# Graph-attention heads taken in pairs on the two column halves of TensorE, with the output transposed and the ELU moved into the stage

**Profile.** One profiled execution on the slowest core, in us unless ns is written; L12 is line 12 of the kernel. 1 busy time (PEld: TensorE's weight loads), 2 busy tenths in 40 slices (PEclk: granted clock), 3 DMA queues, 4 the chain that ended last, 5 costly groups with the idle time before them and its releaser, 6 DMA issues.

```text
span 1028.3 us, 16475 instructions
## 1 busy us (share of the span) xinstructions
PE 938.6 (91%) x6107; PEld 634.6 (62%) x6107; DVE 754.3 (73%) x1434; ACT 410.0 (40%) x408; POOL 90.5 (9%) x57
## 2 busy tenths in 40 slices
PE   2887679999999977999999999999999899999994
PEld 1332234444454536999999999999454566556541
DVE  5699985541555459999999999996689457677674
ACT  4932111311112115777777777777532131211210
POOL 0137530000000025000000000000000000000000
PEclk9998989899999996999999999999999999999996
DMA  9613212000421122000000000000000001112110
GB/s 371 260 65 130 84 56 80 23 0 1 149 82 59 49 104 75 29 1 29 29 2 28 27 0 27 0 0 22 33 1 0 1 28 48 65 37 74 38 48 16
DMA packets 17355, 55.83 MB, mean 54 GB/s; under 512 B 2123, under 2 KB 3019, under 8 KB 17310
## 3 DMA queue, kind: packets, MB, share of 16 engines
q1 hardware_dynamic: 17310, 55.22, 14.8%
HBM read 51.35 MB, written 3.87 MB: 54 GB/s over the span
## 4 chain that ended last, share of the span: by engine, by line
PE 75%; DVE 14%; issue 6%; ACT 3%; DMA 1%; DVEq 0%; POOL 0%
PE ps L1340 21%; PE ps L1268 19%; PE ps L1221 16%; PE ps L1353 10%; PE ps L1383 2%; DVE r_at L799 2%; ACT r_at L491 1%; PE ps L1484 1%; PE ps L1236 1%; DVE r_x L815 1%; PE ps L1199 1%; DVE bns L810 1%; DVE rv L722 1%; PE ps L1406 1%; DVE pre L827 1%
## 5 line engine op out<-in xcount | busy, mean ns | idle before, releaser
L1340 PE MATMUL ps<-r_s,r_st 128*128 (+1 forms) x1936 | 228.1, 274 | 0.0
L1340 PEld LDWEIGHTS ps<-r_s,r_st 128*128 128x128 f32 x1936 | 225.5, 194 | 0.0
L985 DVE SCALAR_TENSOR_TENSOR r_at<-r_at,es_pair 128x1354 f32<-128x1354 f32 x88 | 147.1, 1672 | 9.8 <-ACT r_at L590 3.9
L578 ACT ACTIVATE r_st<-ps 128x1408 f32<-128x1408 f32 x88 | 118.3, 1345 | 81.3 <-PE ps L1353 81.3
L988 DVE CUSTOM_DVE_ANT_0 r_at<-r_at,r_s 128x1354 f32<-128x1354 f32 x88 | 140.6, 1597 | 3.8
L1268 PE MATMUL ps<-r_y,r_s 128*128 (+3 forms) x924 | 107.1, 277 | 0.8 <-DVE r_s L1100 0.8
L1268 PEld LDWEIGHTS ps<-r_y,r_s 128*128 128x128 f16 x924 | 69.0, 98 | 38.1 <-DVE r_s L1100 1.0
L1268 PE MATMUL ps<-r_at 128*128 128x512 f16 x363 | 82.6, 387 | 3.1 <-DVE r_at L1130 3.1
L1210 PE MATMUL ps<-r_xs,r_at 128*128 128x512 f16 x242 | 61.5, 417 | 24.6 <-DVE pre L827 18.4
L1221 PE MATMUL ps<-r_xs,r_s 128*128 128x512 f16 x363 | 81.3, 388 | 1.8 <-DVE r_xs L848 1.8
L1221 PE MATMUL ps<-r_y,r_at 128*128 128x512 f16 x363 | 80.0, 379 | 0.0
(11 more groups left out here) (224 smaller groups left out, 1097.9 us busy)
## 6 DMA issues: line engine op xcount, KB each, us to landing
r_st<-in_adj_dram SPq DMA_DIRECT2D x22, 677.0 KB, 3.9
r_s<-in_adjT_dram SPq DMA_DIRECT2D x3, 2112.0 KB, 19.4
r_at<-e_dst_rows SPq DMA_DIRECT2D x8, 677.0 KB, 3.8
r_st<-in_adj_dram SPq DMA_DIRECT2D x6, 704.0 KB, 4.0
r_xs<-in_adj_dram SPq DMA_DIRECT2D x5, 704.0 KB, 4.0
r_y<-in_xT_dram SPq DMA_DIRECT2D x4, 704.0 KB, 8.3
r_x<-in_x_dram SPq DMA_DIRECT2D x1, 2816.0 KB, 27.6
out_dram<-r_x SPq DMA_DIRECT2D x10, 256.0 KB
```

Source lines behind the costliest of these rows:

```text
L578: nc.scalar.activation(PT[:, s % 2, :], ps[:, b:b + 3, :].rearrange("p b i -> p (b i)")[:, 0:NP], ACT.Copy).then_inc(pt_ready, 1)
L985: ch(v.scalar_tensor_tensor(out=G[:, b, :], in0=drow[:, hh, 0, :], scalar=es_pair[:, s:s + 1], in1=drow[:, hh, 1, :], op0=ALU.add, op1=ALU ...
L1340: last = mm(ps[:, bank, c0:c0 + HW], PT[:, s % 2, bass.ts(j, P)], Wh[:, j, bass.ts(h, 1), :].rearrange("p h d -> p (h d)"), start=(j == 0) ...
```

**Timings so far.**

| | before |
|---|---|
| median of 3 runs | 1028.61 us (1026.54 to 1042.37) |
| profiled execution, its span | 1028.3 us |
| TensorE busy | 938.6 us, 91% |
| TensorE weight load busy | 634.6 us, 62% |
| VectorE busy | 754.3 us, 73% |
| ScalarE busy | 410.0 us, 40% |
| mean granted TensorE clock | 0.968 |
| clock granted between 560 and 740 us | 1.00 |

**Computes.**

```python
Wh = jnp.einsum('nf,hfd->hnd', x, W)              # 8 heads, 64 features each
e_src = jnp.einsum('hnd,hd->hn', Wh, a1)
e_dst = jnp.einsum('hnd,hd->hn', Wh, a2)
e = jax.nn.leaky_relu(e_src[:, :, None] + e_dst[:, None, :], 0.2)
e = jnp.where(adj[None] > 0, e, NEG)
att = jax.nn.softmax(e, axis=-1)
h = jnp.einsum('hnm,hmd->hnd', att, Wh)
h = jax.nn.elu(h)
enc = jnp.transpose(h, (1, 0, 2)).reshape(x.shape[0], -1)
out = jax.nn.relu(enc @ W1.T + b1)                # 512 -> 256
out = jax.nn.relu(out @ W2.T + b2)                # 256 -> 128
out = jax.nn.relu(out @ W3.T + b3)                # 128 -> 256
out = out @ W4.T + b4                             # 256 -> 512
```

**Modification.**

- Two heads with the same tile form a step of a pair, 44 in all. Both are turned, both are copied out of PSUM, and then one product takes both.
- In the product the 128 x 64 features of one head are stationary and the 128 x 128 probabilities are moving. Head 0 of the pair writes partitions 0 to 63 of the output, head 1 partitions 64 to 127, and the two alternate for each of the 11 blocks. The output stands transposed, features on partitions, as the MLP wants it.
- TensorE no longer runs one step behind: its order is turn 2u, turn 2u + 1, product u. ScalarE's order is both exponentials, both copies.
- The row sums come from the exponential's accumulator. Their inverses are turned, stored to DRAM and loaded back spread over 64 partitions each. Output, inverse, normalisation and ELU are done per group of 4, 4 and 3 tiles of a pair (12 groups) inside the stage, some steps later.
- The transposes of `enc`, their copies and the ELU after the last head are gone; the MLP reads the groups directly.
- Loops over pairs of heads are unrolled. The row of `e_dst` and its leaky copy lie in separate buffers.

The core of the diff (of the removed lines only the product and the transposes are shown):

```diff
+        SPANS = [(0, 4), (4, 8), (8, T)]
+        GS = len(SPANS)
+        NG = HP * GS
+        def span(g):
+            t0, t1 = SPANS[g % GS]
+            return g // GS, t0, t1 - t0
...
+            def spread_inverse(g):
+                hp, t0, nt = span(g)
+                i, w = t0 * P, nt * P
+                sp.wait_ge(inv_taken, g + 1)
+                for c in range(2):
+                    sp.dma_start(inv_dram[2 * hp + c, i:i + w].rearrange("(t i) -> t i", t=nt),
+                                 inv_row[c * nt:(c + 1) * nt, g % 2, :]).then_inc(inv_stored, 16)
+                sp.wait_ge(inv_stored, 32 * (g + 1))
+                if g >= 2:
+                    sp.wait_ge(enc_norm, g - 1)
+                for c in range(2):
+                    sp.dma_start(inv_bc[c * HD:(c + 1) * HD, g % 2, 0:w],
+                                 inv_dram[2 * hp + c, i:i + w].partition_broadcast(HD)).then_inc(ld_inv[g % 2], 16)
+            for g in range(NG):
+                if g % GS == GS - 1 and g // GS + 2 < HP:
+                    sp.wait_ge(d_used, 2 * (g // GS + 1))
+                    load_d(g // GS + 2)
+                spread_inverse(g)
...
+            def soft_heads(n, h, t):
+                act.wait_ge(g_ready, n + 1)
+                if n >= 2:
+                    act.wait_ge(pt_ps, n - 1)
+                nc.scalar.activation(PR[n % 2][:, 0:N], G[:, n % 2, :], ACT.Exp, scale=-1.0,
+                                     bias=nmax[:, n % 2:n % 2 + 1],
+                                     accum_out=p_sum[:, h, t:t + 1]).then_inc(p_ready, 1)
+            def take_pt(n, u):
                 act.wait_ge(pt_ps, n + 1)
...
+                if u:
+                    act.wait_ge(o_done, u)
+                b = 3 * (n % 2)
+                nc.scalar.activation(PT[:, n % 2, :], ps[:, b:b + 3, :].rearrange("p b i -> p (b i)")[:, 0:NP],
                                      ACT.Copy).then_inc(pt_ready, 1)
+            def take_out(g):
+                hp, t0, nt = span(g)
+                act.wait_ge(o_done, hp * T + t0 + nt)
+                nc.scalar.activation(encT[:, hp, t0 * P:(t0 + nt) * P], ps[:, 6 + g % 2, 0:nt * P],
+                                     ACT.Copy).then_inc(enc_out, 1)
+            def take_inverse(g):
+                hp, t0, nt = span(g)
+                act.wait_ge(inv_ps, g + 1)
+                if g >= 2:
+                    act.wait_ge(inv_stored, 32 * (g - 1))
+                nc.scalar.activation(inv_row[0:2 * nt, g % 2, :], ps[0:2 * nt, 6 + g % 2, 0:P],
+                                     ACT.Copy).then_inc(inv_taken, 1)
+            def elu_exp(g):
+                hp, t0, nt = span(g)
+                e = elu_t[g % 2][:, 0:nt * P]
+                act.wait_ge(enc_norm, g + 1)
+                if g >= 2:
+                    act.wait_ge(elu_done, g - 1)
+                nc.scalar.activation(e, encT[:, hp, t0 * P:(t0 + nt) * P], ACT.Exp).then_inc(elu_e, 1)
+                act.wait_ge(elu_e, g + 1)
+                nc.scalar.activation(e, e, ACT.Relu, scale=-1.0, bias=ones[:, 0:1]).then_inc(elu_r, 1)
...
+            act.wait_ge(wh_ps, T)
+            for u in range(HP * T):
+                hp, t = divmod(u, T)
+                soft_heads(2 * u, 2 * hp, t)
+                soft_heads(2 * u + 1, 2 * hp + 1, t)
+                if ended(u - 1) is not None:
+                    take_out(ended(u - 1))
+                take_pt(2 * u, u)
+                take_pt(2 * u + 1, u)
+                if ended(u - 1) is not None:
+                    take_inverse(ended(u - 1))
+                if ended(u - 3) is not None:
+                    elu_exp(ended(u - 3))
...
+            take_out(NG - 1)
+            take_inverse(NG - 1)
             relu1(0)
...
+            elu_exp(NG - 1)
...
+            ch = Chain(dve, dve_g)
+            def scores(n, h, t):
+                hp, c = divmod(h, 2)
+                d = drow[:, hp % 2, c, :]
+                if t == 0:
+                    dve.wait_ge(ld_d[hp % 2][c], 16 * (hp // 2 + 1))
+                    ch(v.tensor_scalar(drow_leak[:, c, :], d, LEAK, None, ALU.mult))
+                if n >= 2:
+                    dve.wait_ge(p_ready, n - 1)
+                ch(v.scalar_tensor_tensor(out=G[:, c, :], in0=d, scalar=es[:, h, t:t + 1],
+                                          in1=drow_leak[:, c, :], op0=ALU.add, op1=ALU.max))
+                v.memset(junk[:], 0.0)
+                v.tensor_tensor_reduce(out=G[:, c, :], in0=G[:, c, :], in1=mask[:, t, :], scale=-1.0,
+                                       scalar=BIG, op0=ALU.add, op1=ALU.min,
+                                       accum_out=nmax[:, c:c + 1]).then_inc(g_ready, 1)
+                if t == T - 1:
+                    dve.wait_ge(g_ready, n + 1)
+                    v.memset(junk[:], 0.0).then_inc(d_used, 1)
+            def invert(g):
+                hp, t0, nt = span(g)
+                dve.wait_ge(p_ready, 2 * (hp * T + t0 + nt))
+                if g >= 2:
+                    dve.wait_ge(inv_ps, g - 1)
+                v.reciprocal(p_inv[:, g % 2, 0:2 * nt].rearrange("p (c t) -> p c t", c=2),
+                             p_sum[:, 2 * hp:2 * hp + 2, t0:t0 + nt]).then_inc(inv_ready, 1)
+            def normalise(g):
+                hp, t0, nt = span(g)
+                x = encT[:, hp, t0 * P:(t0 + nt) * P]
+                dve.wait_ge(enc_out, g + 1)
+                dve.wait_ge(ld_inv[g % 2], 32 * (g // 2 + 1))
+                v.tensor_tensor(x, x, inv_bc[:, g % 2, 0:nt * P], ALU.mult).then_inc(enc_norm, 1)
+            def elu(g):
+                hp, t0, nt = span(g)
+                x = encT[:, hp, t0 * P:(t0 + nt) * P]
+                dve.wait_ge(enc_norm, g + 1)
+                dve.wait_ge(elu_r, g + 1)
+                v.scalar_tensor_tensor(out=x, in0=x, scalar=0.0, in1=elu_t[g % 2][:, 0:nt * P], op0=ALU.max,
+                                       op1=ALU.subtract).then_inc(elu_done, 1)
+            for u in range(HP * T):
+                hp, t = divmod(u, T)
+                scores(2 * u, 2 * hp, t)
+                if ended(u - 1) is not None:
+                    invert(ended(u - 1))
+                if ended(u - 3) is not None:
+                    normalise(ended(u - 3))
+                if ended(u - 4) is not None:
+                    elu(ended(u - 4))
+                scores(2 * u + 1, 2 * hp + 1, t)
             ch = Chain(dve, dve_m)
...
+            invert(NG - 1)
+            elu(NG - 2)
...
-                bank, c0 = (6, t * HW) if t < TA else (7, (t - TA) * HW)
+            def turn_p(n):
+                pe.wait_ge(p_ready, n + 1)
+                if n >= 2:
+                    pe.wait_ge(pt_ready, n - 1)
                 for j in range(T):
-                    last = mm(ps[:, bank, c0:c0 + HW], PT[:, s % 2, bass.ts(j, P)],
-                              Wh[:, j, bass.ts(h, 1), :].rearrange("p h d -> p (h d)"), start=(j == 0), stop=(j == T - 1))
+                    last = tr(ps[:, 3 * (n % 2) + j // KD, bass.ts(j % KD, P)], PR[n % 2][:, bass.ts(j, P)], ident[:])
+                last.then_inc(pt_ps, 1)
+            def weigh(u, hp, t):
+                g = hp * GS + t // 4
+                c0 = (t % 4) * P
+                pe.wait_ge(pt_ready, 2 * u + 2)
+                if t % 4 == 0 and g >= 2:
+                    pe.wait_ge(inv_taken, g - 1)
+                for j in range(T):
+                    for c in range(2):
+                        last = mm(ps[c * HD:(c + 1) * HD, 6 + g % 2, c0:c0 + P], Wh[:, j, 2 * hp + c, :],
+                                  PT[:, c, bass.ts(j, P)], start=(j == 0), stop=(j == T - 1))
                 last.then_inc(o_done, 1)
...
-                        last = tr(ps[:, 3 * (s % 2) + j // KD, bass.ts(j % KD, P)], PR[s % 2][:, bass.ts(j, P)], ident[:])
...
+            def turn_inverse(g):
+                hp, t0, nt = span(g)
+                pe.wait_ge(inv_ready, g + 1)
+                pe.wait_ge(enc_out, g + 1)
+                tr(ps[0:2 * nt, 6 + g % 2, 0:P], p_inv[:, g % 2, 0:2 * nt], ident[:]).then_inc(inv_ps, 1)
+            for u in range(HP * T):
+                hp, t = divmod(u, T)
+                turn_p(2 * u)
+                turn_p(2 * u + 1)
+                if ended(u - 1) is not None:
+                    turn_inverse(ended(u - 1))
+                weigh(u, hp, t)
             pe.wait_ge(ld_mlp, 16 * 5)
...
-                    last = tr(ps[:, t % 2, bass.ts(k, P)], enc[:, t, bass.ts(k, P)], ident[:])
...
+            turn_inverse(NG - 1)
...
+                pe.wait_ge(elu_done, NG - GS + n + 1)
```

More of the change, by code:

```diff
@@ L32 @@
 Y_SCALE = 2.0 ** 6
-TA = 6
 H = 8
 HD = D // H
-HW = HD + 1
 LEAK = 0.2
@@ L103, in build @@
         es = sb("es", [P, H, T])
-        es_pair = sb("es_pair", [P, 2 * T])
         ed = sb("ed", [P, 2, H])
         nmax = sb("nmax", [P, 2])
-        rsum = sb("rsum", [P, 8])
+        rsum = sb("rsum", [P, 2])
         brow = sb("brow", [P, D])
@@ L139, in build @@
         o += 4 * N
```

(135 more changed lines are left out.)

**After the run.** The kernel now needs 2.7% more time.

| | before | after |
|---|---|---|
| median | 1027.96 us (4 runs, 1026.54 to 1042.37) | 1057.56 us (4 runs, 1054.12 to 1059.14) |
| ratio | | 1.0271, 95% interval 1.0246 to 1.0297 |
| span of the profiled execution | 1028.3 us | 1056.3 us |
| mean granted TensorE clock | 0.968 | 0.931 |

The kernel became 2.7% slower by the ratio on record; the medians alone differ by 29.6 us, the two profiled executions by 28.0 us. Three cuts of the two traces say where. The second block of 11 transposes in the stage starts at 395.7 us before and at 393.9 us after, 1.8 us earlier. (The first block starts at 390.7 and 387.1 us; TensorE then idles, so the second is the better mark.) From there to the end of the last product it takes 321.3 us before (to 717.0) and 358.5 us after (to 752.4), 37.2 us more. From there to the end of the kernel it takes 311.3 us before and 303.9 us after, 7.4 us less.

What follows compares the result with a forecast made beforehand. TensorE bounded the attention stage at 318 us; the bound was to pass to VectorE at 306, 12 less. About 4 us came back for the last pair's drain, about 9 went after the stage: -17, hence 1010 us, range 992 to 1070.

Steps and rivals of the forecast that it cites:

- The column halves run side by side: Attention product: a pair's 44 matmuls cost 22 passes of 107 to 112 ns, 2.4 us instead of 4.8.
- the case that the halves do not overlap: Strongest opposing case, attention product in fp32: loop 8.6 us, 9.0 with hand-overs, 80 us more over 44 pairs, near 1095 us.
- TensorE's loop: Attention stage, per pair: 2.4 + 1.4 + 2.4 = 6.2 us, perhaps 6.6 with hand-overs, against 7.2 before.
- The bound passes to VectorE: Attention stage: VectorE's work, with leaky rows and group normalisation and ELU, sets 306 us, 12 less than 318.
- The tail loses about 9 us: Between attention stage and MLP, and between MLP parts: ELU tail and encoding transposes no longer intervene, about 9 us less.
- Extra ScalarE work should fit its idle time: Attention stage: the work added to ScalarE was expected to fit where that engine idles; no size of its own.
- imperfect interleaving: Named beside VectorE's lead at the attention stage's start as pulling either way around the sum of -17 us; not sized.

**Why the prediction was wrong.**

The prediction said 1010 us, in the range 992 to 1070, with faster as the likeliest; measured were 1057.56 us against 1027.96, 2.7% slower.

**The main cause** is a wait that the change built into its own order. VectorE's half of the ELU of a group of tiles stood one pair step too early, ahead of the second head's logits, while ScalarE reaches the exponential that it needs only after the copies of the pair before. In ten of 44 pair steps the step was 10.5 to 10.9 us long instead of 6.64, and TensorE's pause of 2.5 to 3.6 us was followed by the lower of its two clock levels, which made the next step 7.9 to 9.5 us long. Together these twenty steps are 61 us over clean ones. With this one VectorE instruction moved one pair step later and nothing else changed, the kernel took 1014.19 us, 43 us less, at a clock of 0.98 through the stage instead of 0.88; the same twenty steps were then 12 us over clean ones. With the instruction left where it was and TensorE's pause filled with transposes that nobody reads, it took 1030.45 us: of the 43 us, 27 were the clock and 16 the wait.

Point by point:

- *The column halves run side by side, 2.4 us for a pair's product.* Right: 44 matmuls in 2.62 us, 9% above the forecast. With the matmuls of each half in a row, not alternating, the product took 4.64 us and the kernel 1099.6 us. The prediction had put 1095 us on the case that the halves do not overlap; that the two lie so close is in part luck, since its step was 9.0 us and the measured one 8.66, and the long ELU steps, 11 us here, were not in its sum. The Trainium skill, page "TensorEngine Tiling (Array Packing)", section "Key Properties", says that different tiles of the array can load weights and multiply in parallel; the trace agrees, 60 ns for a matmul when the halves alternate against 105 ns when they do not.
- *TensorE's loop is then 6.2 to 6.6 us a pair, with a copy of 1.35 us exposed.* Right: 6.64 us in clean steps, 2.62 for the product, 2.56 for the transposes, 1.35 for the copy, and hand-overs.
- *The bound passes to VectorE, stage about 306 us.* Half right. With the ELU moved the stage took 310.3 us against 321.3 before, 11 us less where 12 were forecast, and VectorE was busy 289 us of it. But only in 12 of 43 steps (7.1 to 8.3 us) did VectorE's work fill the step; in clean steps the loop of TensorE and ScalarE ends last. That the stage came out as forecast is in part luck.
- *The tail loses about 9 us.* About right: the stretch from the last product to the end fell by 7.4 us, from 311.3 to 303.9 us, and by 5.7 to 7.3 us in three variants of the new kernel.
- *"Extra ScalarE work should fit its idle time", and imperfect interleaving may pull either way.* This is the step that failed: the prediction put the wait for ScalarE's share of the ELU at nothing, and it cost VectorE 28.4 us of waiting and ten steps 10.5 to 10.9 us long. ScalarE had the time (busy 258 of 359 us), but the prediction added up busy times without laying the engines' instruction lists side by side. VectorE was a pair ahead: its step u ran while ScalarE was still in step u - 1, and the exponential stood at the end of that step, behind the copies. The order of both lists could be read from the diff.
- *The clock.* The prediction took it as full throughout, as it was at 1.00 while TensorE had no pause. It did not ask what the new pauses would do to it. That share alone, 27 us, is nearly the whole measured loss of 28 to 30 us.

The range missed nothing in size (1057.56 lies inside it), but the direction and the central value rested on steps near 6.64 us, and only 22 of 43 were such (6.64 to 7.59 us).

Still open: with the ELU moved, the steps add up to 15 us more than clean ones. By the trace 10.6 us of it lie in steps that VectorE's work fills; no run took any of that work away.

**What to carry to other kernels.**

When work of a later stage is laid into a pipelined loop, write the instruction lists of the engines beside each other with the lead of each engine, and place a consumer only where its producer is already past on the other list; here one place later cost no more than a buffer held for longer. Price a wait twice: once for its length, and once for the clock that TensorE loses after the pause. Outputs of 64 partitions can be put on two column halves of the array; here they ran side by side only when the two alternated instruction by instruction.

**What the runs showed of the hardware that was not expected.**

- The ten pauses of 2.5 to 3.6 us in front of the second head's transposes were followed by work at down to half speed (a product in 3.9 to 4.96 us instead of 2.62), that is 1.2 instead of 2.4 GHz for part or all of it; the granted clock was 0.79 to 0.90 in the steps with the pause and 0.68 to 0.83 in those behind. The longest pauses did not act soonest: behind the seven of 2.5 to 2.7 us the 11 transposes took 2.61 us instead of 1.42, behind the three of 3.6 us only 1.67 to 1.80. Pauses of 1.2 to 1.5 us before every product, with TensorE idle a good fifth of the time, left the clock at full level in the clean steps. With the halves one after the other, though, two products were slowed behind pauses no longer than 0.8 and 1.4 us, so the length of a pause alone does not tell. The Trainium skill, page "TensorE: Matmul & The Clock Gate", section "HAM oscillation — how this bites in real kernels", describes such falls between bursts for waits on DMA; here the waits are on another engine, and the trace agrees that the clock falls behind them.
- Filling a pause with work that nobody reads made the kernel 27 us faster.
- In the product on two column halves the 44 weight loads keep their port busy 2.38 of 2.62 us while matmuls run, though both halves share all rows. The kernel before shows such overlap on the whole array too: from 560 to 650 us weight loads and matmuls are each busy all 90 us. The Trainium skill, page "TensorE: Matmul & The Clock Gate", section "The mechanism", says that weight loads overlap with running matmuls only when the row group differs, and also names a background weight buffer that lets a load go ahead of them; by the measurement the row group need not differ.
